# Expert tiles and last blocks as loops on the engines, and another numbering of the answer rows

**Profiler page.** The page is one execution under the profiler, slowest core; times in us unless marked ns, Lnnn a source line. Parts: engine busy times, 40 slices in busy tenths (PEclk is TensorE's granted clock), DMA queues, the critical chain, the costliest instruction groups (busy, mean ns, idle before and its releaser), DMA issues. The chain is left out here.

```text
span 1797.4 us, 30017 instructions
## 1 busy us (share of the span) xinstructions
PE 1357.8 (76%) x8976; PEld 1186.0 (66%) x8976; DVE 1180.3 (66%) x4084; ACT 949.0 (53%) x2055; POOL 851.9 (47%) x872
## 2 busy tenths in 40 slices
PE   2398998998998998998864088998998899823333
PEld 2277877777777777777753077887887888712222
DVE  7457888888888888888765155555555555535554
ACT  0267666666766766666531265666665665511111
POOL 1324666666566566666635235555555555510000
PEclk9999999999999999999975599999999999855555
DMA  9607222222222222222102433444444444369997
GB/s 356 196 16 160 92 71 93 94 67 96 92 76 85 92 75 89 89 89 75 71 37 95 141 130 131 146 145 142 144 143 141 142 145 143 106 239 344 332 328 274
DMA packets 117820, 248.10 MB, mean 138 GB/s; under 512 B 40480, under 2 KB 54048, under 8 KB 113440
## 3 DMA queue, kind: packets, MB, share of 16 engines
q1 hardware_dynamic: 82848, 157.82, 28.3%
q0 software_dynamic: 26112, 71.60, 10.5%
q10 hardware_dynamic: 8704, 16.78, 2.4%
HBM read 132.57 MB, written 113.57 MB: 137 GB/s over the span
## 5 line engine op out<-in xcount | busy, mean ns | idle before, releaser
L1433 POOL DMA_INDIRECT answers<-yy,dest_i x288 | 288.5, 1002 | 265.3 <-DVE dest L1554 152.0
L1270 POOL DMA_INDIRECT sent<-tn,slot_s x256 | 257.9, 1008 | 126.6 <-issue 66.7
L1523 ACT ACTIVATE hid<-m_bank,b1s 128x512 f32<-128x512 f32 x144 | 97.3, 687 | 176.9 <-issue 122.5
L1655 PE MATMUL m_bank<-ident,tot 128*128 128x128 f32 x256 | 63.0, 427 | 156.2 <-DVE tot L1640 156.2
L1559 DVE TENSOR_TENSOR xl<-m_bank,xh 128x512 fp32r<-128x512 f32 x144 | 94.2, 687 | 121.9 <-ACT xh L1529 73.3
L1482 PE MATMUL s_bank<-w2h,hh 128*128 x576 | 167.2, 290 | 5.3 <-DVE yy L1574 5.3
L1482 PE MATMUL s_bank<-w2h,hl 128*128 x576 | 161.1, 280 | 0.6 <-issue 0.5
L1655 PEld LDWEIGHTS m_bank<-ident,tot 128*128 128x128 f32 x256 | 50.2, 223 | 168.8 <-DVE tot L1640 168.8
L1482 PE MATMUL s_bank<-w2l,hh 128*128 x576 | 160.9, 279 | 0.2 <-issue 0.2
L1465 PE MATMUL m_bank<-xh,w1hs 128*128 128x512 f32 x288 | 122.1, 424 | 45.9 <-DVE xl L1559 28.9
L667 PE MATMUL m_bank<-wvo,band 128*128 128x258 f32 x960 | 132.8, 292 | 19.7 <-POOL band L1306 19.7
(11 more groups left out here) (221 smaller groups left out, 3872.7 us busy)
## 6 DMA issues: line engine op xcount, KB each, us to landing
xin<-sent SPq DMA_DIRECT2D x72, 516.0 KB
got<-answers SPq DMA_DIRECT2D x32, 1024.0 KB, 7.2
xs<-in_x SPq DMA_DIRECT2D x32, 512.0 KB, 8.7
raw<-in_x SPq DMA_DIRECT2D x32, 512.0 KB
residual<-rsum SPq DMA_DIRECT2D x32, 512.0 KB, 3.0
res<-residual SPq DMA_DIRECT2D x32, 512.0 KB, 8.8
out_x<-fin ACTq DMA_DIRECT2D x32, 512.0 KB, 7.3
sent<-w_s SPq DMA_DIRECT2D x16, 512.0 KB
```

What stands on the lines that cost most here:

```text
L1270: eng.indirect_dma_start(sent, bass.IndirectOffsetOnAxis(slot_s[:, par, j, k:k + 1], 0), tn[:, par, k, :], None).then_inc(scattered[par], 16)
L1433: eng.indirect_dma_start(answers, bass.IndirectOffsetOnAxis(dest_i[:, par, k:k + 1], 0), yy[:, par, k, :], None).then_inc(rows_out[par], 16)
L1523: eng.activation(hid[:, f, :], h_bank[f][:, :], ACT.Gelu, bias=b1s[:, par, f:f + 1])\
L1655: last = eng.transpose(m_bank[c][:, k * P:(k + 1) * P], tot[:, par, k, c * P:(c + 1) * P], ident[:, :])
```

**Old kernel.**

- time, median of 3: 1811.32 us (1806.2 to 1813.47)
- profiled execution, its own time: 1799.2 us
- its span: 1797.4 us, 30017 instructions
- TensorE / VectorE / ScalarE / GpSimd busy: 76% / 66% / 53% / 47% of the span
- DMA: 248.10 MB, mean 138 GB/s
- code loaded by the two instruction queues: 1.25 MB and 0.66 MB
- chain of waits that ended last: 8% of the span on the load of `residual` in the third loop, 3% VectorE

**Reference program.**

```python
def _moe(tokens, router_w, w1, b1, w2, b2):          # tokens: 16384 x 256
    logits = tokens @ router_w.T
    rw, re = jax.lax.top_k(jax.nn.softmax(logits, axis=-1), 2)
    rw = rw / jnp.maximum(rw.sum(-1, keepdims=True), 1e-12)
    combine = jnp.zeros((N, E)).at[jnp.arange(N)[:, None], re].set(rw)
    out = tokens
    for e in range(E):
        h = jax.nn.gelu(tokens @ w1[e] + b1[e], approximate=False)
        y = h @ w2[e] + b2[e]
        out = out + combine[:, e:e + 1] * y
    return out
...
t = t + _moe(_ln_t(t), ...)
```

**Change tried.** The numbering of the answer rows changes: token k*128 + p of a block had its two answers in rows 8p + 2k and 8p + 2k + 1 of the block, as partition p has them side by side over all k; now they are in rows 256k + 2p and 256k + 2p + 1 (here p is the partition and k the place in it, of 4). The third loop's load of 1 MB therefore has four pieces of 2 KB for each partition, where it had one of 8 KB. And `tiles_loop`, which the second and third loops use on all engines, keeps the first six and the last four steps written out and runs the others as a loop on the engine, two steps for each turn: 33 turns for the tiles, 13 for the blocks. In such a turn the block's number is a register, so counts of the waits and addresses are worked out from it.

```diff
@@ -279,7 +279,7 @@
-                eng.iota(places[:, :], pattern=[[2 * BT, NB], [2, KT]], base=0, channel_multiplier=2 * KT,
+                eng.iota(places[:, :], pattern=[[2 * BT, NB], [2 * P, KT]], base=0, channel_multiplier=2,
                          allow_small_or_imprecise_dtypes=True).then_inc(pool_const, 1)
@@ -1394,7 +1394,12 @@
         def tiles_loop(eng, n, body):
-            for off in range(-2, n + 2):
+            for off in range(-2, 4):
+                body(Iteration(None, off, n))
+            with eng.Fori(2, n // 2 - 1) as half:
+                for off in range(2):
+                    body(Iteration(half, off, n))
+            for off in range(n - 2, n + 2):
                 body(Iteration(None, off, n))
@@ -1610,9 +1615,9 @@
                         at_ = it.block("G")
-                        eng.dma_start(got[:, par, :, :, :].rearrange("p k j c -> p (k j c)"),
+                        eng.dma_start(got[:, par, :, :, :].rearrange("p k j c -> p k (j c)"),
                                       answers[bass.ds(at_ * (2 * BT), 2 * BT), :].rearrange(
-                                          "(p n) c -> p (n c)", p=P)).then_inc(got_in[par], 16)
+                                          "(k p j) c -> p k (j c)", p=P, j=2)).then_inc(got_in[par], 16)
```

**Estimate beforehand.** The prediction took the DMA engines to bound the last blocks and TensorE the expert tiles. From 1811 us it took 14 for smaller load pieces and added nothing for loop arithmetic: 1797 us, range 1780 to 1850.

**Effect.** Slower: a run takes 0.76% more time than it did.

The changed kernel takes 1823.09 us (median of 11 runs, 1816.96 to 1831.91) against 1811.32 us: a ratio of 1.0076, 95% interval 1.0052 to 1.0099. It is slower, where 1797 us was forecast. The profiled execution took 1821.6 us, span 1819.9.

The account below looks back on a forecast made before the run.

Parts of the forecast that it names:

- a gain of 14 us: Last blocks: loading the answers in pieces of 2 KB instead of 8 KB saves 14 us, taken from 11 to 19.
- The last blocks are bound by the DMA engines: busy 96% of the time.: Last blocks, 1590 to 1790 us: DMA engines busy 96% set the time, with TensorE busy 61 of 200 us.
- Pieces of 8 KB look slower per byte.: Last blocks' loads: 20.8 GB/s for each engine against 24.1 for stores of 2 KB; smaller pieces would save 14 us.
- Register arithmetic counted as nothing.: Expert tiles' loop: register arithmetic before waits should run ahead of TensorE, so nothing was counted for it.
- The rival, 33 jumps at 2.0 us for code loaded again, 1863 us: Expert tiles: TensorE waits for code at each jump back, 66 us in all; chance of any slower result 0.32.
- "I count nothing" for the expert tiles.: Expert tiles: bound by TensorE, 418 busy of 460 us; its work and order stay, so the loop's arithmetic adds nothing.
- a stall that did not happen: Expert tiles: TensorE waiting for code at jumps back, 66 us in all; even a small stall would cancel the gain.
- The likeliest case and its sign: Whole kernel: faster, at 1797 us, chance 0.46, against 0.22 for same and 0.32 for slower.

**Why the prediction was wrong.**

The main cause of the measured loss, as far as the runs show one, is in the last blocks: SyncE issues a block's loads later after VectorE's last sum (median 1.22 us for 0.90), and half of such a delay comes back in every block. With the tiles written out again and everything else of the change kept, the kernel was still 0.52% slower than before (interval 0.29 to 0.75%), where the whole change on the same chip cost 0.58% (0.30 to 0.86%). Forecast there was a gain of 14 us; the stage grew instead, by 5.4 us in the profiles (201.0 to 203.0 us in three with the change, 194.4 to 197.8 in four with neither part of it). That is 0.30%, about half of the loss and the lower end of the interval. Where the rest of the 0.52% lies, no profile here shows: the execution profiled of that kernel, 1787.4 us, was the fastest of its twelve (median 1795.9).

- **"The last blocks are bound by the DMA engines: busy 96% of the time."** This step failed first. A high busy share with short gaps was read as the bound. The stage is a ring: a block's loads are issued when VectorE has finished the block two before it, land some 8.4 us later, and VectorE needs 3.4 us. With SyncE's issue made 1.1 us later and nothing else changed, the stage grew from 196.6 to 215.0 us and the kernel took 0.89% longer, while the loads landed no sooner after their issue. What counts is the time from VectorE's last sum to the end of SyncE's two issues. In means over the 30 blocks that wait for a buffer it is 0.96 us in the four profiles without the change and 1.24 in the three with it; halved, as two blocks are in flight, and times 30, that is 4.3 of the 5.4 us that the stage lost. The wait for the loads, 8.41 us for 8.34, makes up the rest and is inside its scatter (8.19 to 8.42 in the four).
- **"Pieces of 8 KB look slower per byte."** This step was wrong too, and it carried the sum. It set the load queue's 20.8 GB/s for each engine against the store queue's 24.1. But 20.8 GB/s was an average over packets some of which took much longer: one of 8 KB takes 309 ns in the median and 392 in the mean. By the medians (84, 159 and 309 ns for 2, 4 and 8 KB) a packet costs 9 ns beside its bytes, so the small pieces are slower, 24.4 against 26.5 GB/s. And the difference between the queues was not that of the sizes: cut into pieces of 2 KB, the load still took 107 ns a packet in the mean, beside 84 for the stores' 2 KB. Why the loads' packets take longer, no run shows. With the pieces alone changed, the stage took 200.8 us, 4.2 more, where 14 less were forecast; the delay rose to 1.13 us, as SyncE's second issue took longer, which explains about half of it. The Trainium skill, in "DMA: Bandwidth & Descriptors", section "Why small descriptors are slow (HBM only)", says that each packet has a fixed overhead of about 3 cycles, and counts 32 bytes a cycle. The trace agrees with a fixed cost, but shows more: if its 75 ns for 2 KB are the 64 cycles of that count, three cycles are 3.5 ns, an estimate, where the trace has 9.
- **Register arithmetic counted as nothing.** It was weighed only in the tiles, against TensorE. In the last blocks SyncE has nothing to run ahead of: it waits for VectorE, works out the block's address and then issues. The loop of the blocks alone brought the delay from 0.90 to 1.09 us. At the 0.56 us that the late issue cost for each us of delay, 0.19 us in each of the 26 blocks of the loop are 2.8 us; two profiles show 1.9 us in the mean, too near the scatter to stand by itself. The two delays don't add up (1.22 together): with both, the second issue takes 0.47 us in the median, where it takes 0.62 with the pieces alone. Whether the costs add up is open: the times, 0.23% for the pieces alone and 0.23% for the loop alone, each uncertain by about as much, could make 0.52%.
- **The rival, 33 jumps at 2.0 us for code loaded again, 1863 us.** The direction came true by another way. In the tile loop (1080 to 1540 us) the code queues moved nothing, a jump took TensorE's sequencer 0.21 us, and within half a us of 29 of the 32 jumps in the trace of the changed kernel TensorE had no gap over 0.15 us. The Trainium skill, in "Runtime: NRT & Kernel Launch", section "Instruction fetch mechanics", says that a taken branch whose target isn't in the current 2-page window forces a fetch of the target page. No jump here shows such a fetch; whether a longer body would was not tried.
- **"I count nothing" for the expert tiles.** Not settled. The prediction gave the loop's arithmetic in the tiles no time. The profiles of the kernels that loop the tiles on all engines have a stage 6.4 and 3.9 us longer on two chips, and 16.8 us in the pair of the result, but the kernel with the tile loop alone took 1.0027 times as long as the one before (1.0001 to 1.0054), that with TensorE's part of it 1.0071 and that with the other engines' part 1.0020, which no single cause fits.

The range of 1780 to 1850 us held the time, 1823 us, only because it had room for a stall that did not happen; that was luck. The likeliest case and its sign were wrong.

**What to carry to other kernels.**

A stage with two blocks in flight can keep the DMA engines 96% busy, as here, and still be paced by the way round: buffer free, issue, landing, compute. Before counting on faster transfers, follow one block round the timeline and see what lies between "buffer free" and "issued"; a loop's address arithmetic on the issuing engine belongs there, and so does a longer issue for more pieces. And compare transfer sizes within one queue and by the time of a packet, not by bytes over the busy share of different queues: here the loads' 2 KB took 107 ns in the mean and the stores' 84.

**What was not expected of the hardware.**

- In the last blocks a DMA packet takes 75 ns for each 2 KB and 9 ns beside (84, 159, 309 ns, medians of thousands), and a 4-byte one 9 ns (hundreds).
- In the two slow tiles looked at closely, one of each kernel, TensorE's signals came late by the trace, which models where a matmul ends. In the kernel before the signal of the matmul that the trace ends at 1098.04 us came at 1100.99, and four signals, whose matmuls end over 3.6 us (1099.85 to 1103.46), came within 0.31 us (1105.31 to 1105.62). ScalarE and VectorE, which wait for them, stood still for up to 4.2 us. The cause was not tried.
